# Plain fetches and VectorE adds for the first three tiles' rows of the second layer, and later ScalarE queries

## The chip, the cores and the metric

One core of a Trainium2 chip runs the whole program. The metric is device time of one execution in microseconds (us), as the median of several runs. A profiled execution gives a trace: every instruction of every engine with its start and its length, and the DMA queues.

## The reference

Two blocks of a gated network over 4 x 512 tokens of width 512. The second half of the first block is a mixture of 8 experts of which each token takes 2; the first half of the second block is an attention over a context:

```
x = x + tanh(g_xattn[0]) * experts_by_token_id(norm(x), ctx)
x = x + tanh(g_ffn[0])   * sum over 2 of 8 experts(norm(x))      # "second layer" of routed work
x = x + tanh(g_xattn[1]) * attention(norm(x), ctx, ctx)          # 32 heads of 64 tokens each; 512 feature columns attend to each other
x = x + tanh(g_ffn[1])   * (dense(norm(x)) + low-rank by 2 of 8 routers)
```

Here it matters that the attention's queries of a token tile are `norm(x)` after both expert rows of each of its tokens have been added to `x`.

## The kernel before

The tokens lie in `xs` as 16 tiles of 128 tokens by 512 columns of float32, resident in SBUF all the time. Tokens are sorted by expert into 39 tiles; each tile's products are scaled and stored as rows of 512 in DRAM (`y2_dram`). A table `row2` has for each token the two rows that belong to it. When all rows are stored, GpSimd fetches them back tile by tile with an indirect DMA that adds in flight to `xs` (`add_rows`, line 544): `first(t)` the one row of every token of tile t, `second(t)` the other. As both add to the same bytes, `second(t)` waits until `first(t)` has landed.

Each engine runs its own program in order, with semaphores between them; nothing reorders an engine's instructions. The order around the change, at the start of the attention, is this:

- VectorE, after the experts: three memsets, then `bw_lo` (line 1258) and the first half of `w_lo` (line 1260), which are the rounding remainders of the last layer's weights; then, for tiles 0 and 1, `query_stats` (line 1198, waits for both fetches of the tile) and `query_mean` (line 1205); then the attention steps.
- GpSimd: the fetches of tiles 0 and 1, then `query_scale` (lines 523, 525, 610: one column each for scale and shift) for tiles 0 and 1, fetches for tiles 2 and 3, the second half of `w_lo` (line 635), and then a loop over tiles: `query_scale(t + 2)`, `first(t + 4)`, `second(t + 3)`, and from the second turn the sum of attention into `xs` (line 623).
- ScalarE: `weights_hi(0)` (line 841, rounds the first half of the weights), `query` of tiles 0 and 1 (line 798, normalises `xs` into `xq`), `weights_hi(1)`, then the attention steps.
- SP's queue: the second half of the weights (line 470) is fetched when tiles 0 and 1 have all their rows.
- TensorE: the attention steps.

A head of the attention is 64 tokens, and the 512 feature columns are what attends and is attended to; a token tile holds two heads. The attention runs in steps u, four to a tile, one for each 128 query columns. In a step TensorE transposes the exponentials of step u (line 1554), makes the scores of step u + 2 (line 1540), and in every second step multiplies with the values (line 1571). VectorE takes the maxima (line 1210), half the copies of the transposed exponentials (line 1217), and in step 1 of a tile the statistics of the tile two ahead. ScalarE takes the exponentials (line 810), the other half of the copies (line 818), and in step 0 of a tile the `query` of the next one. `comb2[0]` and `comb2[1]` count the landed fetches of even and odd tiles.

Of the kernel before, what the change touches and what calls it, by code (L numbers as in the profile page):

```python
# [24 lines left out]
ALU = mybir.AluOpType  # L25
# [3 lines left out]
P = 128  # L29
B, S, D = 4, 512, 512  # L30
TT = B * S // P
# [22 lines left out]
R_BANKS = (0, 1, 5, 6)  # L54
NORMAL_FIRST = 11
G4 = 4
DENSE_AT = {5: (-9,), 6: (-8, -7), 7: (-6, -5), 8: (-4, -3), 9: (-2, -1)}


# [41 lines left out]
def program(nc, x, tok, ctx, ctxT, small, gw, w1T, b1, w2T, wall, bw, out):  # L101
    outer = ExitStack()
    with outer:
        def sb(stack, name, shape, dt=F32):
            return stack.enter_context(nc.sbuf_tensor(name, shape, dt))

        def sem(name):
            return outer.enter_context(nc.semaphore(name))
# [5 lines left out]
        y2_dram = nc.dram_tensor("y2_dram", (NT2 * P, D), F32).ap()  # L114
# [19 lines left out]
        rank8 = sb(outer, "rank8", [P, E2])  # L134
        mhalf = sb(outer, "mhalf", [P, 2 * G4])
        tab1 = sb(outer, "tab1", [P, NT1], I32)
# [3 lines left out]
        row2 = sb(outer, "row2", [P, 2 * TT], I32)  # L140
        texp1 = sb(outer, "texp1", [P, NT1], I32)
        texp2 = sb(outer, "texp2", [P, NT2], I32)
        unused = sb(outer, "unused", [P, 1])
        shift = sb(outer, "shift", [P, G4])
        st = sb(outer, "st", [P, 2 * G4 * 6])
        mv = sb(outer, "mv", [P, 2 * G4 * 2])
        ve = sb(outer, "ve", [P, 2 * G4])
        rstd = sb(outer, "rstd", [P, 2 * G4])

# [107 lines left out]
        first_part, attention = ExitStack(), ExitStack()  # L257
        wraw = sb(first_part, "wraw", [P, KT * WN])
        w_hi = sb(first_part, "w_hi", [P, KT * WN], F32R)
        w_lo = sb(first_part, "w_lo", [P, KT * WN], F32R)  # L260
# [17 lines left out]
        inv = sb(attention, "inv", [P, 2 * 2 * KT])  # L278
        inv_row = sb(attention, "inv_row", [P, 2 * D])
        av = sb(attention, "av", [P, 2 * D])  # L280
        xfT_hi = sb(attention, "xfT_hi", [P, 2 * G4 * D], F32R)
        xfT_lo = sb(attention, "xfT_lo", [P, 2 * G4 * D], F32R)
        sb(attention, "gap2", [P, (nc.sbuf_bytes_remaining - LAST) // 4 - 64])
# [19 lines left out]
        L1, L2 = L  # L303
        comb1 = [sem(f"comb1_{i}") for i in range(G4)]
        comb2 = [sem(f"comb2_{i}") for i in range(2)]
        xn4_ready = sem("xn4_ready")
        xn4_stored = [sem(f"xn4_stored{g}") for g in range(TT // G4)]
        bn_done, place_ready, rates_ready = map(
# [17 lines left out]
        w_hi_done, w_lo_done, low_ones = map(sem, ("w_hi_done", "w_lo_done", "low_ones"))  # L326
# [10 lines left out]
        def xtile(t):  # L337
            return xs[:, bass.ds(t * D, D)]

        def buf(tensor, b, n=D):  # L340
            return tensor[:, b * n:(b + 1) * n]

        def f32(ap):
            return ap.bitcast(F32)

        def w_half(h):
            return slice(h * KT // 2 * WN, (h + 1) * KT // 2 * WN)
# [48 lines left out]
        def _(sp):  # L396
# [68 lines left out]
            sp.wait_ge(w1_lo_done, NT2)  # L465
            sp.dma_start(bws[0:LR + 1, :], bw).then_inc(s_bw, 16)
            sp.dma_start(wraw[:, w_half(0)], wall[:, w_half(0)]).then_inc(s_wall[0], 16)
            for c in range(2):
                sp.wait_ge(comb2[c], 32)
            sp.dma_start(wraw[:, w_half(1)], wall[:, w_half(1)]).then_inc(s_wall[1], 16)  # L470

            def attend(t):
# [15 lines left out]
            with sp.Fori(0, TT // 2) as k:  # L488
                for c in range(2):
                    t = tile(k, c)  # L490
# [7 lines left out]
        def _(pool):  # L498
            step = Chain(pool, pool_step)
# [11 lines left out]
                               in_=rows_of[:, :].rearrange("p (e f) -> p e f", f=E2),  # L511
# [82 lines left out]
            pool.wait_ge(L2.stored[0], 16 + 16 * ((NT2 + 1) // 2))  # L594
            pool.wait_ge(L2.stored[1], 16 + 16 * (NT2 // 2))

            def first(t):
                if t < TT:
                    if t >= 2:
                        pool.wait_ge(comb2[t % 2], 32 * (t // 2))  # L600
                    add_rows(y2_dram, row2[:, t:t + 1], t, comb2[t % 2])

            def second(t):
                if t < TT:
                    pool.wait_ge(comb2[t % 2], 32 * (t // 2) + 16)
                    add_rows(y2_dram, row2[:, TT + t:TT + t + 1], t, comb2[t % 2])

            def shift_of(j):
# [3 lines left out]
            def query_scale(t):  # L612

                n = NT1 + TT + t + 1
                inverse_deviation(slice(t % 2, t % 2 + 1), stats_ready, rstd_ready, n, DH ** -0.5)
                pool.wait_ge(rstd_ready, 2 + NT1 + t + 1)
                shift_of(t % 2).then_inc(q_shift, 1)
# [4 lines left out]
                x_t = xs[:, t * D:(t + 1) * D]  # L622
                pool.tensor_tensor(x_t, x_t, buf(av, t % 2), ALU.add).then_inc(x_added, 1)

            first(0)
            first(1)
            second(0)
            second(1)
            query_scale(0)
            query_scale(1)  # L630
            first(2)
            first(3)
            second(2)
            pool.wait_ge(w_hi_done, 3)
            pool.tensor_tensor(w_lo[:, w_half(1)], wraw[:, w_half(1)], f32(w_hi[:, w_half(1)]), ALU.subtract).then_inc(w_lo_done, 1)
            for t in range(TT):
                if t + 2 < TT:
                    query_scale(t + 2)
                first(t + 4)
                second(t + 3)  # L640
                if 1 <= t < TT - 1:
                    add_attention(t - 1)
# [12 lines left out]
        def _(sc):  # L655
# [137 lines left out]
            def query(t):  # L793
                sc.wait_ge(q_shift, t.i + 1)
                if t.c >= 2:
                    for r in range(2):
                        sc.wait_ge(s_score[r], KT * (t.i - 1))
                sc.activation(buf(xq, t.b), xtile(t.i), ACT.Identity, scale=rstd[:, t.b:t.b + 1],  # L798
                              bias=shift[:, t.b:t.b + 1]).then_inc(xq_ready, 1)
# [25 lines left out]
            def step4(k, u):  # L825
                if there(k, u + 1):
                    exponent(k, u + 1, 0)
                if u % KT == 1 and there(k, u - 2):
                    factors(tile(k, u // KT - 1))
                if there(k, u):  # L830
                    probs(k, u)
                if there(k, u + 1):
                    exponent(k, u + 1, 1)
                if u % KT == 0 and there(k, u - KT) and there(k, u + KT):
                    query(tile(k, u // KT + 1))
# [3 lines left out]
            def weights_hi(h):  # L839
                sc.wait_ge(s_wall[h], 16)  # L840
                sc.activation(w_hi[:, w_half(h)], wraw[:, w_half(h)], copy).then_inc(w_hi_done, 1)
# [1 line left out]
            weights_hi(0)  # L843
            sc.activation(unused[:, :], tg[:, 0:1], ACT.Exp)
            query(tile(0, 0))
            query(tile(0, 1))
            weights_hi(1)
            for u in range(-2, 8):
                step4(0, u)
            with sc.Fori(1, HEADS // 4 - 1) as k:  # L850
                for u in range(8):
                    step4(k, u)
# [48 lines left out]
            for u in range(10):  # L901
                step4(HEADS // 4 - 1, u)
                for t in DENSE_AT.get(u, ()):
                    step3(t)
# [5 lines left out]
        def _(v):  # L910
            step = Chain(v, dve_step)
# [282 lines left out]


            def query_stats(t):
                v.wait_ge(comb2[t.b], 32 * (t.r + 1))
                v.bn_stats(st[:, 6 * t.b:6 * t.b + 6], xtile(t.i)).then_inc(q_stats, 1)

            def query_mean(t):  # L1200
# [143 lines left out]
            for u in range(10):  # L1344
                step4(HEADS // 4 - 1, u)
                for t in DENSE_AT.get(u, ()):
                    step3(t)
# [379 lines left out]
```

## Time and profile before

| | us |
|---|---|
| median of 3 runs (lowest, highest) | 755.52 (753.62, 756.76) |
| the profiled execution, whole | 756.73 |
| its span, first to last instruction | 755.0 |
| TensorE busy | 632.1 (84%) |
| VectorE busy | 504.2 (67%) |
| ScalarE busy | 421.5 (56%) |
| GpSimd busy | 337.1 (45%) |

The span is what the trace shows; the time of the same execution is 1.7 us more. Busy shares are averages over stages that have different limits; which engine or transfer sets the end of a stage is seen only in that stretch's waits.

### The profile page before, as it was taken

To read this page: it belongs to the slowest core of one execution; us is meant where nothing else is said; L and a number is where in the kernel's file an instruction comes from. 1 tells how busy PE (TensorE), PEld (TensorE's weight loads), DVE (VectorE), ACT (ScalarE), POOL (GpSimd) and SP (SyncE) were. 2 spreads that over 40 slices of the span, in tenths; PEclk is the share of its full clock that TensorE was granted. 3 is DMA by queue.
4 is the path that set the end of the run, shared out by engine and by line. 5 is a ranking of instruction groups with operands and counts; after the bars stand their busy time and mean duration, and the time that the engine had idled before them with its cause. 6 is when DMAs were issued, how large, how long until landed. Compare 5 with 4: busy or idle time off the path is not lost.

```text
span 755.0 us, 16658 instructions
## 1 busy us (share of the span) xinstructions
PE 632.1 (84%) x4871; PEld 483.6 (64%) x4872; DVE 504.2 (67%) x975; ACT 421.5 (56%) x886; POOL 337.1 (45%) x396
## 2 busy tenths in 40 slices
PE   2499999938538999999999917888889888778997
PEld 2388888835336878878788703666566666556775
DVE  8545555317875888888888835777777777654653
ACT  4133333313656778787877726767767767643320
POOL 4422222048257677777777436344535351132200
PEclk9999999978857999999999977999999999998999
DMA  6156766449584233233232254534353431000112
GB/s 224 56 163 214 229 214 212 152 79 140 157 310 130 89 107 105 90 112 97 97 110 85 83 122 89 98 76 95 76 103 70 98 69 43 2 1 29 56 57 84
DMA packets 35103, 83.44 MB, mean 111 GB/s; under 512 B 4413, under 2 KB 4413, under 8 KB 34302
## 3 DMA queue, kind: packets, MB, share of 16 engines
q1 hardware_dynamic: 23518, 55.24, 21.6%
q0 software_dynamic: 11552, 27.79, 18.3%
q8 instruction: 16, 0.26, 0.1%
q14 instruction: 17, 0.14, 0.1%
HBM read 59.43 MB, written 23.59 MB: 110 GB/s over the span
## 4 chain that ended last, share of the span: by engine, by line
PE 66%; DVE 10%; issue 8%; POOL 5%; DMA 5%; ACT 5%; ACTq 1%; DVEq 0%; POOLq 0%; SPq 0%
PE bank L1365 38%; PE bank L1571 7%; PE bank L1554 5%; PE bank L1517 4%; PE bank L1356 4%; DMA xs<-y_dram,row 3%; PE bank L1540 3%; POOL xs L544 3%; ACT prob L810 3%; PE bank L1584 2%; POOL id L380 1%; PE bank L1491 1%; DVE hT_lo L1165 1%; DVE st L961 1%; DVE from_e L942 1%
## 5 line engine op out<-in xcount | busy, mean ns | idle before, releaser
L584 POOL TENSOR_TENSOR w_lo<-w,w_hi 128x352 fp32r<-128x352 f32 x117 | 107.3, 946 | 50.3 <-ACT w_hi L747 50.2
L810 ACT ACTIVATE prob<-bank,negm 128x512 f32<-128x512 f32 x128 | 87.8, 686 | 33.2 <-DVE negm L1210 33.1
L544 POOL DMA_INDIRECT xs<-y_dram,row x48 | 75.9, 1581 | 50.8 <-DMA y_dram<-ysb 35.6
L1540 PE MATMUL bank<-kraw,xq 64*128 64x512 f32 x256 | 72.4, 640 | 16.3 <-ACT xq L798 16.3
L1210 DVE TENSOR_REDUCE negm<-bank 128x1 f32<-128x512 f32 x128 | 81.7, 680 | 5.5 <-PE bank L1540 4.6
L747 ACT ACTIVATE w_hi<-w 128x704 fp32r x78 | 61.8, 793 | 34.6 <-PE bank L1365 28.6
L523 POOL TENSOR_SCALAR ve<-mv 128x1 f32<-128x1 f32 x51 | 9.6, 189 | 152.6 <-DVE mv L1205 89.5
L1217 DVE COPY pT<-bank 128x512 f32<-128x512 f32 x64 | 44.0, 688 | 45.8 <-PE bank L1554 45.7
L1554 PEld LDWEIGHTS bank<-ident,prob 64*128 64x128 f32 x1024 | 38.4, 140 | 55.5 <-issue 55.5
L1554 PE MATMUL bank<-ident,prob 64*128 64x64 f32 x1024 | 46.1, 230 | 22.7 <-ACT prob L810 22.7
L1571 PEld LDWEIGHTS bank<-pT,vraw 128*64 128x64 f32 x1024 | 56.1, 137 | 11.4 <-issue 11.4
L1571 PE MATMUL bank<-pT,vraw 128*64 128x128 f32 x1024 | 62.1, 274 | 0.0
L1365 PE MATMUL bank<-w_hi,x2T_hi 128*128 128x352 f32 x156 | 54.4, 349 | 1.4 <-DVE x2T_lo L1141 1.4
L528 POOL DMA_INDIRECT xg<-x_in,tab x19 | 21.8, 1145 | 75.6 <-DVE xn L966 72.0
L1152 DVE TENSOR_TENSOR w_lo<-w,w_hi 128x512 fp32r<-128x512 f32 x78 | 50.1, 680 | 1.3 <-ACT w_hi L753 1.3
L1365 PE MATMUL bank<-w_hi,x2T_lo 128*128 128x352 f32 x156 | 50.8, 326 | 0.0
L1365 PE MATMUL bank<-w_lo,x2T_hi 128*128 128x352 f32 x156 | 50.8, 326 | 0.0
L818 ACT ACTIVATE pT<-bank 128x512 f32<-128x512 f32 x64 | 37.9, 592 | 22.0 <-PE bank L1554 21.9
L1147 DVE TENSOR_TENSOR w_lo<-w,w_hi 128x352 fp32r<-128x352 f32 x39 | 46.7, 1197 | 3.1 <-ACT w_hi L747 3.1
L753 ACT ACTIVATE w_hi<-w 128x512 fp32r x78 | 46.7, 625 | 1.8
L528 POOL DMA_INDIRECT xg<-xn_dram,tab x39 | 41.8, 1071 | 10.4 <-DVE grow L1136 4.8
L1018 DVE TENSOR_TENSOR aT_lo<-bank,aT_hi 128x512 fp32r<-128x512 f32 x19 | 13.1, 692 | 47.0 <-ACT aT_hi L679 47.0
(239 smaller groups left out, 1663.7 us busy)
## 6 DMA issues: line engine op xcount, KB each, us to landing
y_dram<-ysb SPq DMA_DIRECT2D x58, 256.0 KB, 2.1
w<-w1T_in SPq DMA_DIRECT2D x8, 704.0 KB, 4.5
craw<-ctxT_in SPq DMA_DIRECT2D x4, 1024.0 KB, 8.1
xs<-x_in SPq DMA_DIRECT2D x8, 512.0 KB, 5.0
xn_dram<-xn SPq DMA_DIRECT2D x4, 1024.0 KB, 5.0
kraw<-ctx_in SPq DMA_DIRECT2D x16, 256.0 KB, 2.6
vraw<-ctxT_in SPq DMA_DIRECT2D x16, 256.0 KB, 2.7
out<-res SPq DMA_DIRECT2D x16, 256.0 KB, 2.0
```

The costliest lines, as they stand in the source:

```text
L528: pool.indirect_dma_start(out=buf(xg, b), out_offset=None, in_=src, in_offset=bass.IndirectOffsetOnAxis(ap=table[:, i:i + 1], axis=0)).the ...
L544: pool.indirect_dma_start(out=xs[:, t * D:(t + 1) * D], out_offset=None, in_=y_dram, in_offset=bass.IndirectOffsetOnAxis(ap=row, axis=0), ...
L584: pool.tensor_tensor(buf(w1_lo, i, H2), first_weights(e, i), f32(buf(w1_hi, i, H2)), ALU.subtract).then_inc(w1_lo_pool, 1)
L747: sc.activation(w1_hi[:, i * H2:(i + 2) * H2], first_weights(e, i, 2), copy).then_inc(w1_hi_done, 1)
L753: sc.activation(buf(w2_hi, i), second_weights(e, i), copy).then_inc(w2_hi_done, 1)
L810: sc.activation(prob[:, j * S:(j + 1) * S], score_bank(u, r), ACT.Exp, bias=negm[:, j:j + 1], accum_out=esum[:, i:i + 1]).then_inc(s_exp, 1)
L1152: v.tensor_tensor(buf(w2_lo, i), second_weights(e, i), f32(buf(w2_hi, i)), ALU.subtract).then_inc(w2_lo_done, 1)
L1210: v.tensor_reduce(negm[:, m % RING:m % RING + 1], score_bank(u, r), X, ALU.max, negate=True).then_inc(s_max, 1)
L1365: ins = pe.matmul(dst, a, b, start=start and n == 1, stop=stop and n == 3 * len(pairs))
L1540: pe.matmul(score_bank(u, r), xq[head(r), t.b * D + i * P:t.b * D + (i + 1) * P], kraw[head(r), t.b * D:(t.b + 1) * D], start=True, stop=T ...
L1554: ins = pe.transpose(bank[4 + h][:, (r * KT + i) * DH:(r * KT + i + 1) * DH], prob[head(h), p:p + P], ident[head(h), head(h)])
L1571: ins = pe.matmul(bank[6 + t.b][head(r), q * P:(q + 1) * P], vraw[:, v:v + DH], pT_of(u, r, i), start=i == 0, stop=i == KT - 1)
```

## The change

For tiles 0, 1 and 2 both rows of each token are fetched by plain indirect DMAs into buffers of their own (`yt`, two per tile), with one semaphore each (`y_here`); VectorE adds both to `xs` ahead of the tile's statistics and counts the sums in `x_sum`. Tiles from 3 on keep the accumulating fetches; their counts on `comb2` are lowered by what tiles 0 to 2 no longer add (`SKIP`). SP waits for `x_sum` instead of `comb2`. ScalarE's `query` of tile 1 is put behind step 0 and `weights_hi(1)` behind step 2. GpSimd's second half of `w_lo` moves from ahead of the loop over tiles to the loop's third turn, behind the first sum of attention.

```
+PLAIN = 3
+SKIP = ((PLAIN + 1) // 2, PLAIN // 2)
...
+        yt = sb(attention, "yt", [P, 2 * PLAIN * D])
...
 SP
-            for c in range(2):
-                sp.wait_ge(comb2[c], 32)
+            sp.wait_ge(x_sum, 2)
             sp.dma_start(wraw[:, w_half(1)], wall[:, w_half(1)]).then_inc(s_wall[1], 16)
...
 GpSimd
+            def both_rows(t):
+                for c in range(2):
+                    pool.indirect_dma_start(
+                        out=buf(yt, 2 * t + c), out_offset=None, in_=y2_dram,
+                        in_offset=bass.IndirectOffsetOnAxis(ap=row2[:, c * TT + t:c * TT + t + 1], axis=0)).then_inc(y_here[t][c], 16)
...
             def first(t):
                 if t < TT:
-                    if t >= 2:
-                        pool.wait_ge(comb2[t % 2], 32 * (t // 2))
+                    if t >= PLAIN + 2:
+                        pool.wait_ge(comb2[t % 2], 32 * (t // 2 - SKIP[t % 2]))
...
             def second(t):
                 if t < TT:
-                    pool.wait_ge(comb2[t % 2], 32 * (t // 2) + 16)
+                    pool.wait_ge(comb2[t % 2], 32 * (t // 2 - SKIP[t % 2]) + 16)
...
-            first(0)
-            first(1)
-            second(0)
-            second(1)
+            both_rows(0)
+            both_rows(1)
             query_scale(0)
+            both_rows(2)
             query_scale(1)
-            first(2)
             first(3)
-            second(2)
-            pool.wait_ge(w_hi_done, 3)
-            pool.tensor_tensor(w_lo[:, w_half(1)], ...).then_inc(w_lo_done, 1)
             for t in range(TT):
+                if t == 2:
+                    pool.wait_ge(w_hi_done, 3)
+                    pool.tensor_tensor(w_lo[:, w_half(1)], ...).then_inc(w_lo_done, 1)
                 if t + 2 < TT:
                     query_scale(t + 2)
                 first(t + 4)
...
 ScalarE
             query(tile(0, 0))
-            query(tile(0, 1))
-            weights_hi(1)
             for u in range(-2, 8):
                 step4(0, u)
+                if u == 0:
+                    query(tile(0, 1))
+                if u == 2:
+                    weights_hi(1)
...
 VectorE
             def query_stats(t):
-                v.wait_ge(comb2[t.b], 32 * (t.r + 1))
+                if isinstance(t.i, int) and t.i < PLAIN:
+                    v.wait_ge(y_here[t.i][0], 16)
+                    step(v.tensor_tensor(xtile(t.i), xtile(t.i), buf(yt, 2 * t.i), ALU.add))
+                    v.wait_ge(y_here[t.i][1], 16)
+                    v.tensor_tensor(xtile(t.i), xtile(t.i), buf(yt, 2 * t.i + 1), ALU.add).then_inc(x_sum, 1)
+                    v.wait_ge(x_sum, t.i + 1)
+                else:
+                    v.wait_ge(comb2[t.b], 32 * (t.r + 1 - SKIP[t.b]))
                 v.bn_stats(st[:, 6 * t.b:6 * t.b + 6], xtile(t.i)).then_inc(q_stats, 1)
```

## Rows read from the trace of the kernel before

**Rows 1.** Chain of waits, 400 to 470 us: start, length, what
```profile
443.28 5.13 DMA xs<-y_dram,row
...
448.66 4.98 DMA xs<-y_dram,row
```

**Rows 2.** Timeline of GpSimd: start, length, engine, line, operation, idle before
```profile
441.37 1.60 POOL L544 DMA_INDIRECT xs<-y_dram,row  x1 [12.54 <-DMA y_dram<-ysb]
443.28 1.56 POOL L544 DMA_INDIRECT xs<-y_dram,row  x1 [0.31 <-issue]
...
452.35 0.19 POOL L523 TENSOR_SCALAR ve<-mv 128x1 f32<-128x1 f32 x1 [2.14 <-DVE mv L1205]
...
462.37 3.25 POOL L635 TENSOR_TENSOR w_lo<-wraw,w_hi 128x1168 fp32r<-128x1168 f32 x1
...
485.19 1.90 POOL L623 TENSOR_TENSOR xs<-xs,av 128x512 f32<-128x512 f32 x1
...
493.25 0.19 POOL L523 TENSOR_SCALAR ve<-mv 128x1 f32<-128x1 f32 x1 [6.17 <-DVE mv L1205]
```

**Rows 3.** Timeline of VectorE, ScalarE and TensorE, 442 to 473 us
```profile
442.64 0.69 DVE L1258 TENSOR_TENSOR bw_lo<-bws,bw_hi 65x512 fp32r<-65x512 f32 x1 [2.03 <-ACT bw_hi L838]
...
444.99 1.38 DVE L1260 TENSOR_TENSOR w_lo<-wraw,w_hi 128x1168 fp32r<-128x1168 f32 x1 [1.66 <-ACT w_hi L841]
...
451.22 0.69 DVE L1198 BATCH_NORM_STATS2 st<-xs 128x6 f32<-128x512 f32 x1 [4.85 <-DMA xs<-y_dram,row]
452.07 0.18 DVE L1205 BATCH_NORM_AGGREGATE mv<-st 128x2 f32<-128x6 f32 x1 [0.16 <-DVE st L1198]
...
453.61 0.81 ACT L798 ACTIVATE xq<-xs,shift,rstd 128x512 f32<-128x512 f32 x1 [7.14 <-POOL shift L610]
...
454.57 2.08 PE L1540 MATMUL bank<-kraw,xq 64*128 64x512 f32 x4 [16.32 <-ACT xq L798]
...
456.64 1.29 DVE L1210 TENSOR_REDUCE negm<-bank 128x1 f32<-128x512 f32 x2 [1.95 <-PE bank L1540]
457.26 1.18 ACT L841 ACTIVATE w_hi<-wraw 128x1168 fp32r<-128x1168 f32 x1 [0.44 <-DMA wraw<-wall_in]
...
458.34 0.67 ACT L810 ACTIVATE prob<-bank,negm 128x512 f32<-128x512 f32 x1
...
463.58 0.69 ACT L810 ACTIVATE prob<-bank,negm 128x512 f32<-128x512 f32 x1 [1.28 <-DVE negm L1210]
...
466.44 0.69 DVE L1198 BATCH_NORM_STATS2 st<-xs 128x6 f32<-128x512 f32 x1 [1.70 <-DMA xs<-y_dram,row]
...
470.55 0.60 ACT L818 ACTIVATE pT<-bank 128x512 f32<-128x512 f32 x1
...
471.96 0.71 PE L1554 MATMUL bank<-ident,prob 64*128 64x64 f32 x16 [0.49 <-ACT prob L810]
```

**Rows 4.** Plain fetches of line 528: count, shortest/median/longest ns; issue to landing
```profile
L528 POOL DMA_INDIRECT xg<-xn_dram,tab x39: 964/1073/1204, 223.8 to 418.5; - x39
...
DMA to landing us min/median/max: 3.3/3.5/5.6
```

**Rows 5.** VectorE beside GpSimd: timeline 5 to 34 us; lines 1147 and 1152
```profile
8.71 6.26 POOL L372 TENSOR_TENSOR c_lo<-craw,c_hi 128x2048 fp32r<-128x2048 f32 x1 [5.93 <-ACT c_hi L662]
...
10.48 4.57 DVE L942 TENSOR_TENSOR from_e<-iota,r_t 128x57 f32<-128x57 f32 x1
...
25.30 2.29 DVE L372 TENSOR_TENSOR c_lo<-craw,c_hi 128x2048 fp32r<-128x2048 f32 x1
25.67 2.80 POOL L528 DMA_INDIRECT xg<-x_in,tab  x1 [1.94 <-DVE xn L966]
...
L1147 DVE TENSOR_TENSOR w_lo<-w,w_hi x39: 517/1227/1244, 226.9 to 428.0; 128x352 fp32r<-128x352 f32 x39
...
L1152 DVE TENSOR_TENSOR w_lo<-w,w_hi x78: 677/679/693, 236.3 to 434.0; 128x512 fp32r<-128x512 f32 x78
```

**Rows 6.** Busy time by stretch: us, engines PE, PEld, DVE, ACT, POOL, clock, DMA
```profile
463.00:464.00 1.00, 1.00 (x18) 0.59 (x14) 1.00 (x2) 0.42 (x1) 1.00 (x1) 0.93 0.61 55
```

More of the change, by code:

```diff
@@ L305, in program @@
         comb2 = [sem(f"comb2_{i}") for i in range(2)]
+        y_here = [[sem(f"y_here{t}_{c}") for c in range(2)] for t in range(PLAIN)]
+        x_sum = sem("x_sum")
         xn4_ready = sem("xn4_ready")
@@ L623, in add_attention @@
                 pool.tensor_tensor(x_t, x_t, buf(av, t % 2), ALU.add).then_inc(x_added, 1)
-            first(0)
-            first(1)
-            second(0)
-            second(1)
+            both_rows(0)
+            both_rows(1)
             query_scale(0)
+            both_rows(2)
             query_scale(1)
-            first(2)
             first(3)
-            second(2)
-            pool.wait_ge(w_hi_done, 3)
-            pool.tensor_tensor(w_lo[:, w_half(1)], wraw[:, w_half(1)], f32(w_hi[:, w_half(1)]), ALU.subtract).then_inc(w_lo_done, 1)
             for t in range(TT):
+                if t == 2:
+                    pool.wait_ge(w_hi_done, 3)
+                    pool.tensor_tensor(w_lo[:, w_half(1)], wraw[:, w_half(1)], f32(w_hi[:, w_half(1)]), ALU.subtract).then_inc(w_lo_done, 1)
                 if t + 2 < TT:
```

## Prediction

> **What bounds the kernel now.** I read the chain of waits first, then the timeline of each engine around the place where the second layer ends and the attention begins, because all edits lie there. The expert products end at 438 us; from then TensorE has nothing for 16.32 us, until the first scores at 454.57 [rows 3]. The chain shows what fills that hole: GpSimd waits for the last store of rows until 441.37 [rows 2], and then two accumulating fetches follow each other, each some 5 us from issue to landing [rows 1]. The second fetch into a tile may not be issued before the first has landed, since both add into the same bytes, so a tile's rows take twice that. VectorE takes tile 0's statistics at 451.22, GpSimd makes scale and shift from 452.35, ScalarE normalises at 453.61, and scores start 0.96 later [rows 2, 3]. Two smaller stalls follow. ScalarE waits for the second half of the last weights, rounds it (457.26, a line of 1.18) and only then begins the exponentials, at 458.34, although the first maximum stands at about 457.3 [rows 3]. And VectorE stands still for 1.70 us until tile 2's rows have landed, at 466.44 [rows 3]. Beyond that the loop is the alternation of TensorE and ScalarE: TensorE waits 0.49 for ScalarE's exponentials even without a stall, at 471.96 [rows 3]. So a microsecond saved ahead of the first exponential is one at the end, and one put on ScalarE there is one lost.
>
> **The six plain fetches.** The row table allows no fetch before the store lands, so the first still goes out at 441.37 [rows 2]. A plain fetch of the same 128 rows of 2 KB holds GpSimd for 1.07 us and lands 3.5 us after its start (3.3 to 5.6) [rows 4], and 0.31 passes to the next [rows 2]. The second would start at 442.75, while VectorE subtracts bw_lo (442.64 to 443.33, both inputs in SBUF) [rows 3]. A fetch begun beside such a subtraction took 2.80, ending 0.88 after VectorE's end at 27.59 [rows 5]. So I let the second count from 443.33: it holds GpSimd to 444.21 and lands at 446.8. The third starts at 444.5 and lands at 448.0. The fourth starts at 445.9, is held by VectorE's subtraction of w_lo until 446.37 [rows 3], and lands at 449.9. The first landed at 444.9.
>
> **The adds.** An add of 128x512 with both inputs in SBUF is not in the trace; the subtraction of that shape, also from SBUF, takes 0.68 [rows 5]. Handing over from one VectorE instruction to the next that waits for it costs between nothing and 0.16 (the aggregate in [rows 3]); I take 0.1. VectorE is in its own subtraction until 446.37 [rows 3], which hides all of the first row's landing. Tile 0: adds at 446.4 and 447.2 (the second row was there at 446.8), statistics at 448.0, the aggregate ends at 449.0 instead of 452.25. That is 3.25 gained.
>
> **What the adds meet.** Tile 1's two adds now follow at once on VectorE, just when GpSimd makes tile 0's scale and shift, on the path to the first scores. A VectorE instruction with two SBUF inputs and a GpSimd instruction that reads SBUF exclude each other: 57 columns took VectorE 4.57 us, from 10.48 to 15.05, beside a GpSimd subtraction that ended at 14.97 [rows 5]; 352 columns take 1.23 at the median beside GpSimd where 512 columns alone take 0.68 [rows 5]. In before the three small GpSimd instructions never met one. Now the first waits from 449.1 for the add's end at 449.7 (0.6), and one of the other two waits for the second add (0.6), whose row landed at 449.9. I take 1.2 lost. Bounds: nothing, if one-column instructions slip past, and 1.4 for two whole adds. It is nearest to the rows named, so I take it near the upper end. The Trainium skill ("SBUF — State Buffer", section "Who interferes with whom") has the rule that speaks against this change: a VectorE instruction with two SBUF inputs and a GpSimd one that reads SBUF hold a shared port for a whole instruction, and whichever issues first blocks the other. By that rule the loss would be up to two whole adds, 1.4, and the sum 0.2 smaller; by the durations of the small instructions in the trace of before, which never met such an add, it would be nothing. The large instructions of this trace agree with it.
>
> So the first normalisation and the first scores gain 3.25 - 1.2 = 2.05.
>
> **ScalarE's order.** With the weights out of the way the first exponential starts when its maximum is there, 457.35 - 2.05, and no longer at 458.34 - 2.05: 1.0 more. The query of tile 1 (0.81) moves behind step 0, where ScalarE sat idle 1.28 until 463.58 for a maximum [rows 3]: nothing, if its shift is there. GpSimd issues tile 2's two fetches ahead of that shift (2 x 1.38); from about 451.5 this makes the shift ready near 455.5, against about 459 when ScalarE comes to it. If that cover were gone the price would be the 0.81. The rounding of the second half now stands behind step 2, in front of the exponentials of score 4. It held ScalarE 1.08 (457.26 to 458.34) [rows 3]; TensorE's transposes at 471.96 already wait for just those exponentials, so it is on the path; between nothing (if ScalarE's gaps take it) and 1.08 I take 0.95, as the only gap is the one of about 0.15 ahead of the copy at 470.55 [rows 3]. Its data is no danger: SP now issues the fetch when both sums exist, about 451.5 instead of 453.7, some fourteen microseconds ahead of its use.
>
> **Tile 2.** VectorE adds twice inside the loop, 2 x (0.68 + 0.1) = 1.56, where it stood still 1.70 before [rows 3]: 0.14 gained. Its rows are issued near 451.5 and land near 456.5; VectorE gets there near 461. GpSimd's subtraction of the second weight half (3.25 at 462.37 [rows 2]) would have met those adds; it is moved behind the first sum of attention, into the 6.17 us in which GpSimd waits ahead of 493.25 after the sum at 485.19 ended near 487.1 [rows 2]. 3.25 fits; nothing is lost. Without that cover tile 4's scale would come up to 3.25 late. Tile 3 and later keep their accumulating fetches at the same distance behind the statistics.
>
> **Sum.** 3.25 - 1.2 + 1.0 - 0.95 + 0.14 = 2.24 us. The profiled execution has a span of 755.0 and a time of 756.7, which is 1.2 above the median of the three runs (755.5, from 753.6 to 756.8). Its time would become 754.5, its span 752.8, and the median 753.3, 0.3% faster. I count 0.5%, 3.8 us, as about what a measurement here can tell from no change.
>
> **Rivals.**
> *The adds do not block GpSimd, or ScalarE has room.* Without the 1.2 the median is 752.1; with the 0.95 hidden too it is 751.1, faster by 0.6%. For it: the small instructions are short, and the weights stand between two steps of ScalarE. Against it: rows 5, and the 0.49. TensorE's clock belongs here: it is granted half speed until about 463 [rows 6], 8.5 us after the scores began; denser early work might bring full speed back sooner, which would add to this case.
> *The plain rows land late.* Four fetches are in flight together, which no stretch of before shows for plain ones. At the longest landing, 5.6 [rows 4], tile 0's second row is there at 448.9 instead of before 447.2; 1.7 of the gain is gone and the median is 755.0, no change. Against it: two accumulating fetches in flight each took about 5 [rows 1], near what they take elsewhere.
> *GpSimd's issue becomes the bound (slower).* If each fetch held GpSimd 2.80 [rows 5] plus 0.31, four would last to 453.8, and tile 0's scale would start 1.45 later than in before; with the 1.0, 0.95 and 0.14 as above the median is 755.5 + 1.3 = 756.8. It turns from gain to loss when a fetch holds GpSimd about 2.5 on average, and passes 0.5% at about 3.4, beyond the longest row. VectorE's subtractions can only hold two of the four, so it is unlikely. The Trainium skill (the same page and section) tells of a probe in which such two-input instructions did not hold up GpSimd's DMAs, since writing descriptors needs the other interface; by that this rival would have no chance at all. The row of 2.80 does not agree, and the measurement decides.
>
> **How the numbers follow.** Forecast (752.2 to 754.3): 0.50. First rival (751.0 to 752.1): 0.25. Late rows (754.3 to 755.5): 0.15. Slower than before: 0.10, half of it within 0.5%. Faster by over 0.5% is the better half of the first rival and the part of the forecast that the spread of the runs carries over: 0.27. Slower by over 0.5%: 0.06, the rest of the last case. Within 0.5%: 0.67. The range 751.2 to 755.4 leaves out the best of the first rival and the slower case, somewhat under 0.2. The likeliest case alone is 752.2 to 754.3.
>
> **What the profile after would show.** Right: plain fetches of about 1.07, the second and the fourth longer; the first add near 446.4; first scores near 452.5; GpSimd's three small instructions on tile 0 stretched or spread over about 2.5 us instead of 1.2; the first exponential within 0.1 of its maximum; no VectorE wait for tile 2; the rounding of the second half (1.18) near 466 with TensorE waiting for ScalarE right after it. Wrong: small GpSimd instructions as short as before (then the gain is nearer 3.4); first add waiting for a row after 447; a transposing step after the weights no later than in before's rhythm; GpSimd's moved subtraction delaying tile 4; or scores that stay at half clock past 463.

## The result, and the profile after

The changed kernel takes 752.25 us (median of 17 runs, 750.01 to 754.94) against 755.52 for the kernel before (17 runs, 753.32 to 758.35): ratio 0.9954, interval 0.9941 to 0.9967. That is 3.3 us, with an interval of 2.5 to 4.5, inside the 0.5% that the prediction counted as no change to be told from noise, and at 17 runs each a clear gain. The ratios here and in the table below are estimates of their own, each with its interval; they differ by up to 0.0013 from the quotients of the medians, so differences of about 1 us between two rows of the table are not to be read from medians.

The spans of the two profiled executions, 755.0 and 753.2, would show only 1.8. One reason is that the profiled execution of the change (754.94) is the slowest of its 17. The other is where the changed code begins: in the trace after, the last expert tile is scaled at 440.27 instead of 438.28, 2.0 us later, in code that the change does not touch; over all fourteen traces of this study that point lies between 437.6 and 440.3. So from here on I count from the start of that scaling (VectorE's last `ysb`), and call it zero. Zero is 438.28 in before and 440.27 in after.

The timeline after, with VectorE, GpSimd, ScalarE and TensorE together (start, length, engine, line, operation, idle before):

```profile
443.35 0.96 POOL L604 DMA_INDIRECT yt<-y_dram,row  x1 [12.56 <-DMA y_dram<-ysb]
444.62 0.95 POOL L604 DMA_INDIRECT yt<-y_dram,row  x1 [0.31 <-issue]
...
447.38 1.38 DVE L1278 TENSOR_TENSOR w_lo<-wraw,w_hi 128x1168 fp32r<-128x1168 f32 x1 [1.83 <-ACT w_hi L850]
...
448.68 0.68 DVE L1210 TENSOR_TENSOR xs<-xs,yt 128x512 f32<-128x512 f32 x1
449.39 0.69 DVE L1212 TENSOR_TENSOR xs<-xs,yt 128x512 f32<-128x512 f32 x1
...
450.97 0.18 DVE L1223 BATCH_NORM_AGGREGATE mv<-st 128x2 f32<-128x6 f32 x1 [0.16 <-DVE st L1216]
451.07 0.66 DVE L1210 TENSOR_TENSOR xs<-xs,yt 128x512 f32<-128x512 f32 x1
451.24 0.53 POOL L527 TENSOR_SCALAR ve<-mv 128x1 f32<-128x1 f32 x1 [3.18 <-DVE mv L1223]
451.76 0.69 DVE L1212 TENSOR_TENSOR xs<-xs,yt 128x512 f32<-128x512 f32 x1
451.86 1.03 POOL L529 TENSOR_TENSOR rstd<-ve,mhalf 128x1 f32<-128x1 f32 x1
...
453.29 0.81 ACT L807 ACTIVATE xq<-xs,shift,rstd 128x512 f32<-128x512 f32 x1 [4.43 <-POOL shift L621]
...
457.06 0.69 ACT L819 ACTIVATE prob<-bank,negm 128x512 f32<-128x512 f32 x1 [2.95 <-DVE negm L1228]
...
458.65 0.71 PE L1572 MATMUL bank<-ident,prob 64*128 64x64 f32 x16 [0.61 <-ACT prob L819]
...
466.78 1.18 ACT L850 ACTIVATE w_hi<-wraw 128x1168 fp32r<-128x1168 f32 x1
...
467.04 0.71 PE L1572 MATMUL bank<-ident,prob 64*128 64x64 f32 x16 [0.15 <-ACT prob L819]
...
469.94 0.71 PE L1572 MATMUL bank<-ident,prob 64*128 64x64 f32 x16 [1.27 <-ACT prob L819]
```

And the plain fetches as a group (line 604; shortest, median and longest ns; then us from issue to landing):

```profile
L604 POOL DMA_INDIRECT yt<-y_dram,row x6: 946/948/1031, 443.3 to 454.8; - x6
...
DMA to landing us min/median/max: 3.5/3.8/4.1
```

The chain through the hole has changed its kind. The first add starts at 448.68, the moment VectorE is through with its own subtraction, so rows are no longer what is late; they land in 3.5 to 4.1 us, where the accumulating ones took about 5 twice [rows 1]. Tile 0's aggregate starts 10.70 after zero instead of 13.79 [rows 3]: 3.09 gained. GpSimd's first two small instructions are longer than ever before, 0.53 and 1.03 against 0.19 [rows 2] and 0.59: the first ends 0.04 behind the end of the VectorE add beside it (451.73), the second 0.44 behind the next one's (452.45). The first query is ready 13.02 after zero instead of 15.33, 2.31 gained; the first exponential 3.27 earlier. At 458.65 TensorE's first transposes take 0.71: the clock is full (2.4 GHz) already, where before it was at half (1.2 GHz) until 463 [rows 6]:

```profile
457.00:458.00 1.00, 1.00 (x4) 0.00 (x0) 0.62 (x2) 0.94 (x3) 0.85 (x1) 0.54 0.53 180
458.00:459.00 1.00, 0.39 (x12) 0.38 (x13) 0.96 (x2) 0.74 (x3) 0.81 (x1) 1.00 0.01 4
```

(Busy time by stretch after; the third number from the end is the granted clock.) TensorE's transposes of step 3 are 4.79 earlier than before (26.77 against 31.56 after zero). Then the rounding of the second weight half at 466.78 takes some of it back: the next transposes wait 1.27 for ScalarE, where they waited 0.49 [rows 3], and the gain there is 4.01. It stays so through the loop: the fetch of the last key tile is issued 183.97 after zero instead of 187.92, 3.95 earlier.

### The profile page after: what moved, and what is told of

It is laid out like the page before. It is cut to its first block, busy times and chain, and to the rows that moved or that the text cites. A ratio compares the mean times of both kernels' runs of the same rounds, so it can differ in the third digit from the quotient of the medians.

```text
span 753.2 us, 16672 instructions
## 1 busy us (share of the span) xinstructions
PE 632.8 (84%) x4871; PEld 484.9 (64%) x4872; DVE 507.5 (67%) x981; ACT 421.9 (56%) x886; POOL 334.5 (44%) x396
## 4 chain that ended last, share of the span: by engine, by line
PE 67%; DVE 10%; issue 8%; ACT 6%; POOL 5%; DMA 3%; ACTq 1%; DVEq 0%; SPq 0%; POOLq 0%
PE bank L1383 39%; PE bank L1589 7%; PE bank L1572 5%; PE bank L1535 4%; PE bank L1558 4%; PE bank L1374 4%; POOL xs L548 3%; ACT prob L819 3%; PE bank L1602 2%; PE bank L1509 1%; POOL id L385 1%; DVE hT_lo L1176 1%; DMA xs<-y_dram,row 1%; DVE st L972 1%; DVE from_e L953 1%
## 5 line engine op out<-in xcount | busy, mean ns | idle before, releaser
L548 POOL DMA_INDIRECT xs<-y_dram,row x42 | 66.6, 1585 | 33.6 <-DMA y_dram<-ysb 23.1
```

Source lines behind the costliest of these rows:

```text
L548: pool.indirect_dma_start(out=xs[:, t * D:(t + 1) * D], out_offset=None, in_=y_dram, in_offset=bass.IndirectOffsetOnAxis(ap=row, axis=0), ...
```

## The experiments

Each ran beside the kernel before on the same chip; the chip is not the same for all rows, so rows are compared by their ratios. "To the last keys" is the time from zero to the issue of the last key tile, in the one profiled execution; "rest" is from there to the end of the span.

| run | median | ratio to before (interval) | to the last keys | rest |
|---|---|---|---|---|
| before | 755.5 | | 187.92 | 128.80 |
| the change | 752.25 | 0.9954 (0.9941, 0.9967) | 183.97 | 128.96 |
| e1_old_scalar_order | 750.60 | 0.9938 (0.9916, 0.9961) | 185.49 | 126.32 |
| e2_orders_only | 754.89 | 0.9993 (0.9975, 1.0010) | 188.28 | 126.24 |
| e3_no_lock | 752.04 | 0.9949 (0.9930, 0.9968) | 184.03 | 129.17 |
| e4_weights_after_step1 | 750.55 | 0.9935 (0.9916, 0.9954) | 182.89 | 127.24 |
| e5_again | 752.65 | 0.9953 (0.9936, 0.9970) | 184.36 | 129.07 |
| e6_kept_warm | 749.46 | 0.9920 (0.9902, 0.9938) | 182.39 | 126.14 |
| e7_no_lock_weights1 | 750.19 | 0.9938 (0.9917, 0.9960) | 183.14 | 126.21 |
| e8_all_warm (five of six executions) | 747.34 | 0.9892 (0.9876, 0.9909) | 181.53 | 129.03 |
| e9_before_warm | 755.42 | 1.0000 (0.9984, 1.0017) | 188.09 | 127.55 |
| e10_old_order_warm | 752.98 | 0.9964 (0.9948, 0.9980) | 186.15 | 126.31 |
| e11_two_plain_warm | 752.21 | 0.9950 (0.9931, 0.9969) | 184.49 | 129.12 |
| e12_all_warm_again | 748.42 | 0.9912 (0.9888, 0.9937) | 181.30 | 126.68 |

The last column is a warning. No edit lies there, and yet it takes values from 126.1 to 129.2. In that stretch, where the attention ends and the last layer begins, TensorE pauses, and the granted clock falls once or twice, each time elsewhere. The rest goes with it: the mean granted clock from 640 to 700 us is 0.91 in the six traces with a rest of 128.8 or more, and 0.94 to 0.97 in the eight with 127.6 or less. e8 and e12 are one program and stand on either side. Busy time by stretch of the change, then of e6:

```profile
660.00:670.00 10.00, 6.50 (x28) 3.98 (x28) 3.97 (x8) 4.85 (x10) 3.85 (x9) 0.83 0.00 0
670.00:680.00 10.00, 7.98 (x36) 5.83 (x36) 7.97 (x34) 3.79 (x9) 2.77 (x9) 0.99 0.01 2
680.00:690.00 10.00, 9.35 (x31) 6.47 (x32) 2.90 (x6) 1.94 (x4) 2.48 (x5) 0.67 0.07 26
```

```profile
650.00:660.00 10.00, 8.00 (x76) 6.72 (x72) 5.72 (x13) 6.08 (x10) 4.59 (x13) 0.66 0.01 2
660.00:670.00 10.00, 8.29 (x43) 6.10 (x44) 5.70 (x20) 3.89 (x9) 2.59 (x7) 1.00 0.00 0
...
680.00:690.00 10.00, 10.00 (x54) 8.26 (x53) 7.34 (x26) 4.97 (x12) 2.01 (x6) 1.00 0.15 55
```

The whole times show it too: of the 17 executions of the change, the five with the lowest mean granted clock (0.944 to 0.947) took 752.96 to 754.94, the six with the highest (0.952 to 0.954) 750.01 to 751.28. So a single span cannot judge an edit of one microsecond here, and medians of a few runs hardly; what an edit does is read between zero and the last keys.

**Which part of the change makes the gain.** First the fetches and adds with ScalarE's old order:

```
             query(tile(0, 0))
+            query(tile(0, 1))
+            weights_hi(1)
             for u in range(-2, 8):
                 step4(0, u)
-                if u == 0:
-                    query(tile(0, 1))
-                if u == 2:
-                    weights_hi(1)
```

> The changed kernel with ScalarE's old order: the query of tile 1 and the rounding of the second weight half stand ahead of the first exponential again. My theory (the gain is the sum of terms read from aligned traces): the first exponential waits for that rounding, whose data is there about 3.7 us after its issue, so it starts about 0.4 us later than in the changed kernel, and the 0.8 us that the rounding costs behind step 2 comes back: about 0.4 us faster than the changed kernel, 751.9. Rival (the order is half of the gain): 1.0 or more slower than the changed kernel, 753.3 or above. Rival (TensorE's clock): the pause ahead of the first exponential keeps the granted clock at half for some microseconds longer, as before the change, and up to 1.5 us are lost, 753.5.

Measured: 750.60, ratio 0.9938. ScalarE waits for tile 1's shift and rounds (timeline of ScalarE), and TensorE's first transposes wait 2.36 at half clock (timeline of TensorE):

```profile
454.81 0.81 ACT L807 ACTIVATE xq<-xs,shift,rstd 128x512 f32<-128x512 f32 x1 [2.93 <-POOL shift L621]
455.53 1.16 ACT L850 ACTIVATE w_hi<-wraw 128x1168 fp32r<-128x1168 f32 x1
456.60 0.67 ACT L819 ACTIVATE prob<-bank,negm 128x512 f32<-128x512 f32 x1
```

```profile
458.17 1.12 PE L1570 MATMUL bank<-ident,prob 64*128 64x64 f32 x16 [2.36 <-ACT prob L819]
```

The first exponential starts 17.91 after zero, 1.1 later than in the change and not 0.4, because the fetches of tile 2 stand ahead of tile 1's shift on GpSimd. To the last keys it needs 1.5 more than the change, and 1.1 more than the repeated change (e5, below), whose clock also came back late. Its median is nevertheless 1.6 lower, with intervals that overlap and a short rest (126.32) in its one trace. By the times alone the order could not be decided; e10 below tries it with TensorE kept busy.

Then the orders alone, on the kernel before (ScalarE as in the change, GpSimd's subtraction in the third turn):

```
...
-            query(tile(0, 1))
-            weights_hi(1)
             for u in range(-2, 8):
                 step4(0, u)
+                if u == 0:
+                    query(tile(0, 1))
+                if u == 2:
+                    weights_hi(1)
```

> The kernel before with the new orders alone: ScalarE's query of tile 1 behind step 0, the rounding behind step 2, GpSimd's subtraction of the second weight half behind the first sum of attention; all fetches add in flight as before. My theory: the first exponential starts 1.0 us earlier than before, the rounding costs 0.8 of it again, and tile 2's statistics still wait for their rows, whose fetch starts with the same scale; so 755.3, within 0.5 us of the kernel before. Rival (the order is half of the gain): 1.5 us or more faster, 754.0. Rival (TensorE's clock): an earlier full clock alone gives 1 to 1.5 us, 754.2, seen as transposes of 0.71 us instead of 1.1 in step 0.

Measured: 754.89, 0.9993, no difference. The mechanism is as expected: the first exponential starts 0.75 earlier after zero (19.31 for 20.06), tile 2's statistics still wait for rows (2.04), and the rounding is paid in step 4 (TensorE waits 1.26). The rival of an early full clock was not put to the test, as the clock came back late here too (transposes of 1.12 and 1.09). So the orders by themselves give nothing, and the plain fetches with the adds carry the gain.

```profile
466.44 0.69 DVE L1201 BATCH_NORM_STATS2 st<-xs 128x6 f32<-128x512 f32 x1 [2.04 <-DMA xs<-y_dram,row]
```

```profile
472.73 0.71 PE L1557 MATMUL bank<-ident,prob 64*128 64x64 f32 x16 [1.26 <-ACT prob L811]
```

(VectorE's and TensorE's timeline of that run.)

**The adds beside GpSimd.** Tile 1's adds are made to begin behind tile 0's shift:

```
                 if isinstance(t.i, int) and t.i < PLAIN:
+                    if t.i == 1:
+                        v.wait_ge(q_shift, 1)
```

> The changed kernel, but VectorE begins tile 1's adds only when GpSimd has made tile 0's shift, so that they no longer meet GpSimd's three small instructions. My theory: these take 0.19, 0.57 and 0.27 us again instead of 0.53, 1.03 and 0.27, the first scores start 0.8 us earlier after the last store, tile 1's query is still in time, and the median is 751.5. Rival (the small instructions were longer for another reason, such as the fetches ahead of them): they stay long, and the median is that of the changed kernel, 752.3. Rival (tile 1 becomes late): ScalarE waits at tile 1's query, and it is slower, 753.

GpSimd's timeline of it:

```profile
448.32 0.19 POOL L527 TENSOR_SCALAR ve<-mv 128x1 f32<-128x1 f32 x1 [2.95 <-DVE mv L1225]
448.60 0.58 POOL L529 TENSOR_TENSOR rstd<-ve,mhalf 128x1 f32<-128x1 f32 x1
449.28 0.27 POOL L621 TENSOR_SCALAR shift<-mv,rstd 128x1 f32<-128x1 f32 x1
449.71 1.47 POOL L604 DMA_INDIRECT yt<-y_dram,row  x1 [0.16 <-issue]
```

The small instructions are short again, and from the aggregate's start to the query 1.53 pass, as in before (1.54), where the change has 2.32. So it was the adds, and the price was 0.79 in that trace. The Trainium skill ("SBUF — State Buffer", "Who interferes with whom") says that a VectorE instruction with two SBUF inputs contends with a GpSimd instruction that reads SBUF. These traces agree with it for instructions on one column too: 0.19 became 0.53, as it waited for the rest of the add beside it. The first scores start 1.04 earlier after zero than in the change, 0.25 of it because the aggregate came earlier. But the total does not move (752.04), and neither does the way to the last keys (184.03): in this trace the clock came back 8.2 us after the first scores, in the change's 3.7, and the transposes of step 2 stand at 23.07 and 23.10. Against e5, whose clock also came back late, 0.33 remains.

**The rounding.** It is moved into the pause that ScalarE has while VectorE adds tile 2's rows:

```
-                if u == 2:
+                if u == 1:
                     weights_hi(1)
```

> The changed kernel with the rounding of the second weight half behind step 1 instead of step 2, where ScalarE stood idle 1.74 us for a maximum while VectorE added tile 2's rows. My theory (the rounding behind step 2 costs about 0.8 us): all of it comes back, TensorE's transposes of step 4 wait about 0.5 us for ScalarE instead of 1.27, and the median is 751.5. Rival (the place does not matter, as the loop gives it back later): the same as the changed kernel, 752.3.

ScalarE's timeline, then TensorE's:

```profile
460.66 1.20 ACT L850 ACTIVATE w_hi<-wraw 128x1168 fp32r<-128x1168 f32 x1
462.53 0.69 ACT L819 ACTIVATE prob<-bank,negm 128x512 f32<-128x512 f32 x1 [0.67 <-DVE negm L1228]
```

```profile
466.74 0.71 PE L1572 MATMUL bank<-ident,prob 64*128 64x64 f32 x16 [0.51 <-ACT prob L819]
```

After the rounding ScalarE still waits 0.67 for the maximum, so the rounding costs nothing there, and TensorE's wait in step 4 is 0.51 again instead of 1.27. To the last keys it is 1.08 less than in the change, of which 0.23 was there before the rounding (step 3 at 26.54 for 26.77); in this trace the loop gives nothing back, against the rival. The median of 750.55 points the same way, but the intervals overlap, so the times alone do not settle it.

**The clock.** The change once more, without an edit:

> The changed kernel itself once more, beside the next ones on the same chip. In the six traces so far the granted clock came back to full between 3.7 and 11.3 us after the first scores, and a second dip between 650 and 690 us lies differently in each. My theory: its steps up to the first scores repeat within 0.1 us of the first trace, and what differs after them is where the two returns of the clock fall; median near 752. Rival (the order of the instructions sets the return): full clock again less than 4.5 us after the first scores.

```profile
444.81 2.12 POOL L604 DMA_INDIRECT yt<-y_dram,row  x1 [0.30 <-issue]
...
448.61 0.53 POOL L527 TENSOR_SCALAR ve<-mv 128x1 f32<-128x1 f32 x1 [1.68 <-DVE mv L1223]
449.22 0.58 POOL L529 TENSOR_TENSOR rstd<-ve,mhalf 128x1 f32<-128x1 f32 x1
```

```profile
451.16 3.79 PE L1558 MATMUL bank<-kraw,xq 64*128 64x512 f32 x8 [13.23 <-ACT xq L807]
455.56 1.12 PE L1572 MATMUL bank<-ident,prob 64*128 64x64 f32 x16 [0.61 <-ACT prob L819]
456.44 2.05 PE L1558 MATMUL bank<-kraw,xq 64*128 64x512 f32 x4
```

```profile
444.74 1.38 DVE L1278 TENSOR_TENSOR w_lo<-wraw,w_hi 128x1168 fp32r<-128x1168 f32 x1 [1.71 <-ACT w_hi L850]
...
449.34 0.69 DVE L1212 TENSOR_TENSOR xs<-xs,yt 128x512 f32<-128x512 f32 x1 [0.26 <-DMA yt<-y_dram,row]
```

(GpSimd's timeline, then TensorE's, then VectorE's.) Median 752.65, ratio 0.9953: the total repeats. The steps up to the scores did not repeat within 0.1: the first scores are 0.79 earlier after zero than in the first trace. Of that, 0.34 is an earlier aggregate. The other 0.45 is the `rstd` instruction, which was not held this time: tile 1's second add waited 0.26 for its row and came when `rstd` was already running, so that only `ve` was held. That row was late because its fetch, begun 0.07 behind the start of VectorE's subtraction of w_lo, took 2.12 and not 0.95, and ended 0.81 behind the subtraction's end. And the first transposes are at half clock (1.12). Step 3 is reached 27.17 after zero, 0.40 later than in the first trace, though the scores began 0.79 earlier. So an early return of the clock is worth about 1.2 at this place. From the first exponential to the transposes of step 3 it is 9.98 in the two traces with the early return (the change and e4) and 11.17 to 11.18 in those with the late one (e3, e5 and e7). Which of the two a run gets is not set by the order of instructions: the traces of the change, e3, e4 and e5 have the same order in TensorE's program up to there and return after 3.7, 8.2, 4.5 and 8.5 us.

Then TensorE is kept busy through the hole with products that nothing reads:

```
+            for _ in range(14):
+                pe.matmul(bank[4][:, :], ident[:, :], ones[:, :].unsqueeze(1).to_broadcast([P, 4, P]), start=True, stop=True)
             for u in range(-2, 8):
                 step4(0, u)
```

> The changed kernel with 14 products of TensorE that nothing uses, put into the hole between the last expert products and the first scores, about 0.86 us each. Theory (part of the hole's cost is the half clock after it): the granted clock stays full, the first eight scores take about 1.9 us instead of 3.8, the second maximum and with it the transposes come earlier, and it is 0.5 to 2 us faster than the changed kernel, 751. Rival (the start is bound by ScalarE and VectorE): the scores are faster but the transposes come at the same time, 752.3. Rival (slower): the last product ends after the queries are ready and the scores start late, 753.

```profile
437.57 12.18 PE L1619 MATMUL bank<-ones,ident 128*128 128x512 f32 x28
451.02 1.99 PE L1558 MATMUL bank<-kraw,xq 64*128 64x512 f32 x8 [1.27 <-ACT xq L807]
454.47 0.71 PE L1572 MATMUL bank<-ident,prob 64*128 64x64 f32 x16 [1.46 <-ACT prob L819]
```

Median 749.46, 0.9920, 3.2 us below the change as it ran beside it (e5). The eight scores take 1.99 instead of 3.79, and to the last keys it is 1.97 less than e5. The other 1.2 of the median is not in the stretch that I can attribute.

The same on the kernel before, with 18 products:

> The kernel before with 18 unused products of TensorE in its hole (about 0.86 us each, 15.5 together), so that the clock does not fall there. Theory (the clock's return is worth the same in both kernels): about 2 us are gained as in the changed kernel with 14 such products, so 753.5, and the change is worth 3 to 4 us at full clock too. Rival (before, the rounding of the weights and tile 2's rows hide the half clock): less than 1 us is gained, 755, and the change's worth grows to 5 or 6 us when TensorE is kept busy.

```profile
454.81 1.99 PE L1540 MATMUL bank<-kraw,xq 64*128 64x512 f32 x8 [1.24 <-ACT xq L798]
460.04 0.94 PE L1554 MATMUL bank<-ident,prob 64*128 64x64 f32 x16 [3.24 <-ACT prob L810]
460.71 2.08 PE L1540 MATMUL bank<-kraw,xq 64*128 64x512 f32 x4
```

No gain at all (1.0000): my theory fell and the rival came, and with TensorE kept busy the change is worth 6 us (0.9920 against 1.0000). The scores are as fast, but then TensorE waits 3.24 us for exponentials that stand behind the rounding. The granted clock, full up to 460, is 0.66 from 460 to 461 and 0.50 from 461 to 462, and the next scores take 2.08 again. And the changed kernel with the old order and the 14 products:

> The changed kernel with ScalarE's old order (as in the first run) and the 14 unused products. At full clock from the first score the return of the clock cannot favour either order. Theory (from the traces: the old order starts the exponentials about 1.9 us later, as they wait for the rounding, and gets 0.8 back in step 3): about 1 us slower than the new order with the products, 750.5. Rival (the old order is better, as its time of 750.6 against 752.3 had it): 1 us faster than the new order with the products, 748.5.

```profile
452.76 2.49 PE L1556 MATMUL bank<-kraw,xq 64*128 64x512 f32 x8 [2.05 <-ACT xq L807]
458.89 1.12 PE L1570 MATMUL bank<-ident,prob 64*128 64x64 f32 x16 [3.63 <-ACT prob L819]
```

0.9964 against 0.9920: with the old order the kernel is 3.3 us slower (3.8 to the last keys), three times what I expected. But its trace is no test of the old order at a full clock. The granted clock fell inside the eight scores, which took 2.49 and not 1.99, so ahead of the pause of 3.63 that the old order makes, and behind a pause of 2.05 ahead of the scores, which both orders have and which was 1.27 in e6 (busy time by stretch of e10):

```profile
453.00:454.00 1.00, 1.00 (x6) 0.51 (x6) 0.11 (x1) 0.00 (x0) 0.73 (x1) 1.00 0.96 387
454.00:455.00 1.00, 1.00 (x4) 0.00 (x0) 1.00 (x2) 0.00 (x0) 0.85 (x3) 0.55 0.77 201
```

How much of the 3.3 us is the order's own and how much that fall's stays open; where the clock came back late in both, the old order cost 1.1 to the last keys (e1 against e5). The new order is worth nothing alone (e2), its worth beside the fetches could not be told from the times (e1), and with the products the kernel with it is 3 us faster than the one with the old order.

**Tile 2.** Plain fetches for two tiles only, with the 14 products (`PLAIN = 2`; GpSimd issues `first(2)`, tile 1's scale, `first(3)`, `second(2)`):

> The changed kernel with plain fetches for tiles 0 and 1 only (tile 2 fetched by two accumulating ones behind tile 0's scale), and the 14 unused products. Theory: tile 2's second row lands some 10.5 us after its first issue, at about 23.7 us after the last scaled tile, and VectorE, which is there at about 20, waits 3 to 4 us where it adds 1.4 us now: 1.5 to 2.5 us slower than three plain tiles with the products, 751.5. Rival (my forecast for that part, 0.14): no difference, 749.5.

```profile
462.53 0.69 DVE L1217 BATCH_NORM_STATS2 st<-xs 128x6 f32<-128x512 f32 x1 [2.86 <-DMA xs<-y_dram,row]
```

0.9950 against 0.9920, 2.1 more to the last keys: VectorE waits 2.86 for rows where it adds 1.4 otherwise. The third tile is worth more the sooner the loop gets there; in the kernel before that wait was 1.70 [rows 3].

**Together.** e3 and e4 in one, without and with the products, the latter twice:

> The changed kernel with both repairs: VectorE's adds of tile 1 begin behind GpSimd's shift of tile 0, and the rounding of the second weight half stands behind step 1. My theory: the two sums add up where the clock returns at the same place, 0.8 to 1.0 for the first scores and 0.8 to 1.1 for the rounding, so 750.4. Rival (the earlier start is lost again to the half clock): only the rounding's part remains, 751.3.

> Both repairs and the 14 unused products of TensorE in the hole. My theory: the products must not outlast the hole, which is now some 13 us; then full clock from the first score, no luck in its return, and all parts together: 749.5. Rival (products do not help): 750.4, as with the repairs alone.

> Both repairs and the 14 unused products once more: one of its six executions had lasted 1285.77 us. If that belongs to the kernel, another such execution shows; if not, all lie between 746 and 751 and the median is about 748.

Without the products 750.19 (0.9938), where 750.4 was expected; its trace needs 1.22 less to the last keys than e5, whose clock came back late too. With the products 747.34 and 748.42 (0.9892 and 0.9912), where 749.5 was expected: the fastest version, 6.7 to 8.2 us below the kernel before by these ratios and 3 to 5 below the change. One of the six executions of e8 lasted 1285.77 us and is left out of its median; none of the six of e12, the same program, did (747.73 to 749.70), and no trace shows its cause.

## Why the prediction was right or wrong

It forecast 753.3 within 751.2 to 755.4, most likely within 0.5%, and 752.25 was measured, a ratio of 0.9954. Term by term, from the aligned traces of the change and of its repetition:

| term (us gained) | forecast | the change | e5_again |
|---|---|---|---|
| tile 0's rows, adds, statistics | 3.25 | 3.09 | 3.43 |
| adds beside GpSimd | -1.2 | -0.78 | -0.33 |
| first exponential not behind the rounding | 1.0 | 0.96 | 0.97 |
| tile 2, to step 3 | 0.14 | 1.52 | 0.32 |
| rounding behind step 2 | -0.95 | -0.78 | -0.77 |
| sum at step 4 | 2.24 | 4.01 | 3.62 |
| at the last keys | | 3.95 | 3.56 |

The time came nearer than its terms. The sum at step 4 was forecast as 2.24 and is 4.01 and 3.62; taken off 755.5, these give 751.5 and 751.9, inside the first rival (751.0 to 752.1). That 752.25 still lies at the edge of the likeliest case (752.2 to 754.3) is in part luck. Two terms carry most of the difference: the price of the adds beside GpSimd, taken too large, and TensorE's clock, put at nothing.

- **The fetches and adds.** Right in size: VectorE's own subtraction is what the first add waits for, so the landing is hidden. The step under it, that VectorE's subtractions hold the second and the fourth fetch, failed in the first trace and held for the fourth in the second. In the first all four took 0.95; the second and the fourth had begun 0.25 us ahead of the subtractions (444.62 and 447.12 against 444.87 and 447.38). In e5 the fourth took 2.12. Over the eleven traces with plain fetches the fourth was held in six (1.58 to 2.14) and the second in three (1.36 to 1.43), each time when it began 0.06 us or more behind the start of the subtraction; a fetch beside an add took 1.47 in e3. The Trainium skill ("SBUF — State Buffer", "Who interferes with whom") tells of a probe in which such VectorE instructions did not stall DMAs. For these indirect fetches the traces do not agree: 2.12 where 0.95 is usual.
- **The adds meet GpSimd.** The mechanism was there and was shown by e3; the size was not. I let two of the three small instructions lose a whole add. One lost about 0.34 in both traces, as the add beside it had already begun; the second lost 0.45 in one trace and nothing in the other, because the fourth row, still on its way after a held fetch, kept the second add back by 0.26. The other traces without e3's wait show the same pair: where the fourth fetch ran free, the way from the aggregate to the query cost 0.78 to 0.79 more than in before (the change, e4, e10, e11), and where it was held 0.33 to 0.46 more (e1, e5, e6).
- **ScalarE's order.** Both halves were right in kind, 1.0 gained and 0.95 (measured 0.78) lost, and so was that tile 1's query is hidden. That ScalarE has a pause one step earlier which takes the rounding whole (e4) I had not seen: in the trace of before, the pause at that place comes from VectorE's wait for rows.
- **The moved subtraction.** Right: it took 3.30 at 484.39, and GpSimd then still waited 3.53 for VectorE before tile 4's scale at 491.23, which is 4.0 earlier after zero than in before.
- **TensorE's clock.** This is the term the sum lacked. I named it in a rival, without a price. It is worth 1.2 of the 4.0 in the first trace, and nothing in the second.
- **The rival of 751.1**, in which nothing of the lock and of the rounding remains, is what e7 made by hand; 750.19 was measured. Late rows and a slow GpSimd occurred only in part: over the eleven traces the longest landing was 5.0 and the longest fetch 2.14, and no add of tile 0 waited for its row.
- **What stays open.** The traces give 3.6 to 4.0 where the medians give 3.3 and 3.0. The difference is smaller than the 2 to 3 us by which the stretch after the last keys differs between traces of different clock, but that this is its cause was not shown, as the other executions left no trace. What sets how early the clock returns is open as well. Nor was it tried what keeping TensorE busy after 650 us would bring.

## What to carry to other kernels

Here two accumulating fetches into the same bytes cost two landings in a row; two plain fetches and two adds cost one landing and 1.4 us, and most of the landing lay behind work that is there anyway. Before placing an add with both inputs in SBUF, see which GpSimd instruction on the critical path runs beside it: a wait in front of the add brought the first query up to 0.79 us earlier here, though the whole time did not show it alone (e3). Before calling a step of a forecast missed, read it in a second trace of the same kernel. And when executions of one kernel differ by more than the edit, align the traces at an event that the edit cannot touch and end at the last event before the noisy stretch.

## What the runs showed of the hardware

The granted clock came back to full between 3.7 and 11.6 us after TensorE's first scores, for the same eight instructions of 3.78 us followed by pauses of 0.61 to 2.36 us; the change itself had 3.7 in one execution and 8.5 in another. From full clock it fell behind a pause of 3.24 us (e9) and, in e10, inside the scores that followed a pause of 2.05 us; behind pauses of 1.78 (e11) and 1.74 us (e12) it did not:

```profile
454.44 0.71 PE L1574 MATMUL bank<-ident,prob 64*128 64x64 f32 x16 [1.74 <-ACT prob L819]
```

(TensorE's timeline of e12.) GpSimd's instructions on a single column, which never varied by more than some hundredths before, are as exposed to a VectorE instruction with two SBUF inputs as large ones: 0.19 became 0.53. For an indirect fetch less than a tenth of a microsecond decides: begun 0.06 to 0.09 us behind the start of VectorE's subtraction of 1.38 us it took 2.10 to 2.14 (e1, e5, e6), begun at most 0.02 behind it or ahead of it 0.94 to 0.95 (e3, e4, e10, e11 and the change).
